# Half of the first loads on ScalarE's queue, every first LayerNorm block on VectorE, one filler product

## The chip, the cores and the metric

One Trainium2 chip, all 8 NeuronCores. Each core works on its own part of the batch and of the sequence, and no core exchanges anything with another. The metric is the device time of the slowest core, in microseconds (us). TensorE is the engine for matrix products; VectorE, ScalarE and GpSimd are the three engines for elementwise work; SyncE issues DMAs. In the profile they are PE (PEld for its weight loads), DVE, ACT, POOL and SP; an SPq row is an issue of a DMA on SyncE.

## The reference

The input is `hidden_states` with shape (4, 512, 512). The block is `x = x + mamba(layernorm(x))` and then `x = x + ffn(layernorm(x))`, all in fp32:

```python
proj = ln(x) @ W_in.T;  u, gate = split(proj)            # 512 -> 2 x 1024
u = silu(causal_conv(u, conv_w, 4 taps) + conv_b)
ts, B, C = rms(split(u @ W_x.T));  dt = softplus(ts @ W_dt.T + b_dt)
A = -exp(A_log)                                          # (1024, 16)
state = state * exp(dt * A) + dt * u * B                 # scan over the tokens
y = (sum_n state * C + u * D) * silu(gate);  x = x + y @ W_out.T
# ffn: 4-bit weights unpacked as scale * (w - (zero + 1)), silu(gate) * up, down
```

`_layernorm` subtracts the mean of the 512 features of a token and divides by the square root of the variance plus 1e-5.

## The kernel before, in words

A batch of 4 with 2 halves of the sequence each gives the 8 cores. A core loads 512 tokens: its own 256 and 256 of history (zeros for the first half). It computes u and dt for all 512, the outputs for its own 256. The tokens lie in four blocks of 128 on the partitions: `x_raw[:, t, :]`, t = 0 to 3, 256 KB each. Five programs, one for each engine, are written out by hand and meet at semaphores; each engine works in the order of its program, and a wait blocks all that stands behind it on that engine.

The change touches the start alone. The lines are those of the kernel before:

- **SyncE** issues the four blocks (L451), with `a_neg` (the logs of A, 64 KB) between the first and the second (L453), then the first weights (`wraw`, L459), the indices (L464), the taps (L467), and so on, all on one queue. Each block has a semaphore of its own.
- **VectorE** makes the statistics of block after block (L1160), in order. `norm_moments` aggregates them and adds epsilon (L73, L75). When the square root is there, `norm_apply` takes the reciprocal (L85), computes an offset -mean * rstd of four columns (L88), and normalises blocks 0, 1 and 2 in place (L91). Later it makes the low parts of the transposed x (L1165) and `xt_own` (L1168).
- **ScalarE** loads the table set of the exponential (L919), waits for the logs, makes A = -exp(A_log) (L921, L923), loads the table set of the square root (L924), and then, in this order: the high part of the first weights (`split_w(0)`, L930, waits for `wraw`), the square root (`norm_std`, L80), block 3 of the LayerNorm from the offset (`norm_apply_act`, L98), `split_w(1)`, and the four high parts of the transposed x (L949).
- **GpSimd** makes the low part of each weight block behind its high part (`rest_w`, L1395), and behind the first one small work on indices (L1423 to L1434).
- **TensorE** runs six warm-up products (L585), then transposes the blocks in the order 0, 3, 1, 2, four transposes each (L589); the transposes of the last block release the four feature groups to ScalarE. The projections follow (L51 to L53): every fp32 product is made as three products of high and low parts. The first one needs the high and the low part of the transposed x, and the low part of the weights. Later comes L672, the mean squares of the features behind the projection stage.

Behind these lie the scan over 32 groups of states and the feed-forward part. They are not changed.

Of the kernel before, what the change touches and what calls it, by code (L numbers as in the profile page):

```python
# [15 lines left out]
ALU = mybir.AluOpType  # L16
ACT = mybir.ActivationFunctionType

P = 128
# [7 lines left out]
TB, TM = L // P, OWN // P  # L27
# [28 lines left out]
class Norm:  # L56


    def __init__(self, sb, sem, stage, blocks, src, dst):
        self.blocks, self.src, self.dst = blocks, src, dst  # L60
        self.stats, self.mv = sb(f"{stage}_stats", [P, blocks, 6]), sb(f"{stage}_mv", [P, blocks, 2])
        self.var_e, self.std, self.rstd = (sb(f"{stage}_{n}", [P, blocks]) for n in ("var_e", "std", "rstd"))
        self.st_done, self.mv_done = sem(f"{stage}_st"), sem(f"{stage}_mv")
        self.ve_done, self.std_done = sem(f"{stage}_ve"), sem(f"{stage}_std")
        self.rstd_done, self.xn_done = sem(f"{stage}_rstd"), sem(f"{stage}_xn")
        self.offset = None


def norm_moments(dve, n):
# [13 lines left out]
def norm_apply(dve, n, blocks):  # L83
    dve.wait_ge(n.std_done, 1)
    dve.reciprocal(n.rstd[:, :], n.std[:, :]).then_inc(n.rstd_done, 1)  # L85
    dve.wait_ge(n.rstd_done, 1)
    if n.offset is not None:
        dve.scalar_tensor_tensor(out=n.offset[:, :], in0=n.mv[:, :, 0], scalar=-1.0, in1=n.rstd[:, :],  # L88
                                 op0=ALU.mult, op1=ALU.mult).then_inc(n.rstd_done, 1)
    for t in range(blocks):  # L90
        dve.tensor_scalar(n.dst[:, t, :], n.src[:, t, :], n.mv[:, t, 0:1], n.rstd[:, t:t + 1],  # L91
                          ALU.subtract, ALU.mult).then_inc(n.xn_done, 1)


def norm_apply_act(act, n, blocks, done):
    act.wait_ge(n.rstd_done, 2)
    for t in blocks:
        act.activation(n.dst[:, t, :], n.src[:, t, :], ACT.Identity, bias=n.offset[:, t:t + 1],  # L98
                       scale=n.rstd[:, t:t + 1]).then_inc(done, 1)


class Region:
# [15 lines left out]
def build(nc, x, live_in, w_in, conv_w, conv_b, w_x, w_dt, a_log, d_skip, group_mean, w_out,  # L118
# [54 lines left out]
    with ExitStack() as ctx:  # L173
        def sb(name, shape, dt=F32):
            return ctx.enter_context(nc.sbuf_tensor(name, shape, dt))

        def sem(name):
            return ctx.enter_context(nc.semaphore(name))


        ident, xr = sb("ident", [P, P]), sb("xr", [P, TM, H])
        a_neg, dsk, live = sb("a_neg", [P, DT, NS]), sb("dsk_sb", [P, DT]), sb("live_sb", [P, 1])
# [33 lines left out]
        gain, b_pad = at("gain", [P, RG, 4, OWN]), at("b_pad", [P, HB, NS, BLK])  # L216
# [20 lines left out]
        x_raw, xc = at("x_raw", [P, TB, H]), at("xc", [P, 2, L])  # L237
# [44 lines left out]
        tp, ip, fp = bank[4:8], bank[1:4], bank[0]  # L282
# [14 lines left out]
        member_p, x_sum_p = bank[7][:, 0:KH * PARTS3], bank[0][0:PARTS3, 0:OWN]  # L297

        norm1 = Norm(sb, sem, "ln1", TB, x_raw, x_raw)
        norm1.offset, xn_act = sb("ln1_offset", [P, TB]), sem("xn_act")  # L300
        norm2 = Norm(sb, sem, "ln2", TM, xr, xn)


        x_in = [sem(f"x_in{t}") for t in range(TB)]
        w_in_s = [sem(f"w_in_s{i}") for i in range(RAW)]
        index_in, a_in, conv_in, wx_in, rows_raw_in, late_in = (
            sem(n) for n in ("index_in", "a_in", "conv_in", "wx_in", "rows_raw_in", "late_in"))
# [138 lines left out]
        with nc.Block() as block:  # L446
            @block.sync
            def _(sp):

                for t in range(TB):  # L450
                    sp.dma_start(x_raw[:, t, :], x[:, t, :]).then_inc(x_in[t], 16)  # L451
                    if t == 0:
                        sp.dma_start(a_neg[:, :, :], a_log).then_inc(a_in, 16)  # L453

                def load_w(j):
                    if j >= RAW:
# [105 lines left out]
                for i in range(RQ, len(units)):  # L562
                    if i % UP == RQ % UP and i // UP + 1 < PAIRS:
                        p = i // UP + 1
                        sp.wait_ge(picked, gu_units(p - 2))
                        load_rows(p)
                    p, late = divmod(i - (AHEAD - UP + 3), UP)
# [12 lines left out]
            def _(pe):  # L580
# [2 lines left out]
                pe.wait_ge(pad_blank, 1)  # L583
                for _ in range(WARM_UP):
                    pe.matmul(fp, ident[:, :], b_pad[:, 0].rearrange("p n x -> p (n x)"), start=True, stop=True)  # L585
                for t, ready, count in ((0, norm1.xn_done, 1), (3, xn_act, 1), (1, norm1.xn_done, 2), (2, norm1.xn_done, 3)):
                    pe.wait_ge(ready, count)
                    for k in range(KH):
                        turned = pe.transpose(tp[k][:, P * t:P * (t + 1)], x_raw[:, t, P * k:P * (k + 1)], ident[:, :])  # L589
                        if t == 2:  # L590
                            turned.then_inc(tp_done, 1)

                def features(m):

# [287 lines left out]
                for f in range(FT):  # L882
# [7 lines left out]
                    for i, c0 in enumerate(gu_columns(f)):  # L890
# [9 lines left out]
                        if f % 2 == 0 and i == 0:  # L900
                            pe.wait_ge(offset_in[f // 2 % 2], 48 * (f // 4 + 1))
                        last = pe.matmul(gu[f % 2][0:r, i, :], offset_gu[:, f // 2 % 2, s], x_sum[:, :],
                                         start=False, stop=True)
# [12 lines left out]
            @block.scalar  # L916
            def _(act):

                act.preload_act_table_set(LN_EXP_SET)  # L919
                act.wait_ge(a_in, 16)  # L920
                act.activation(a_neg[:, :, :], a_neg[:, :, :], ACT.Exp).then_inc(a_exp, 1)  # L921
# [20 lines left out]

                split_w(0)
                norm_std(act, norm1)
                norm_apply_act(act, norm1, range(TB - 1, TB), xn_act)
                split_w(1)
                for k in range(KH):
                    act.wait_ge(tp_done, k + 1)
# [7 lines left out]
                for m in range(DT):  # L956
# [3 lines left out]
                    if m >= 2:  # L960
                        act.wait_ge(u_done, m - 1)
                    act.activation(xc[:, m % 2, :], ip[m % 3][:, :], ACT.Identity,  # L962
                                   bias=cb[:, m:m + 1], scale=cw[:, m, TAPS - 1:TAPS]).then_inc(xc_first, 1)
# [178 lines left out]
            def _(dve):  # L1142
# [16 lines left out]
                    dve.wait_ge(x_in[t], 16)  # L1159
                    dve.bn_stats(norm1.stats[:, t, :], x_raw[:, t, :]).then_inc(norm1.st_done, 1)  # L1160
                norm_moments(dve, norm1)
                norm_apply(dve, norm1, TB - 1)
                for k in range(KH):
                    dve.wait_ge(hi_done, k + 1)
                    dve.tensor_tensor(xt_lo[:, k, :], tp[k][:, :], xt_hi[:, k, :].bitcast(F32),  # L1165
# [3 lines left out]
                for m in range(DT):  # L1169
                    for j in range(TAPS - 1):  # L1170
# [3 lines left out]
                        else:  # L1174
                            dve.wait_ge(tap_step, m * (TAPS - 2) + j)
                        dve.scalar_tensor_tensor(  # L1176
                            out=xc[:, m % 2, s:], in0=ip[m % 3][:, 0:L - s],
# [423 lines left out]
```

## Time and profile before

| | us |
|---|---|
| Median of 3 runs | 284.89 |
| Lowest and highest | 284.44, 319.64 |
| The profiled execution | 285.83 |
| Its span, slowest core (7) | 284.1 |
| Spans of the 8 cores | 277.2 to 284.1 |

Busy shares of the span on core 7: TensorE 91%, VectorE 85%, GpSimd 76%, weight loads 65%, ScalarE 61%. A span runs from the first to the last instruction of a core; the time of an execution holds a little more than the span of its slowest core. Times within the trace count from the span's start on the core in question. A DMA row shows its issue; its landing is seen in the wait of whoever uses the data. A record of an engine that waits for a port is longer than its work. Idle time ahead of a row stands in square brackets, with what ended it.

### The profile page before, as it was taken

What the parts mean: (1) busy time and instruction counts of PE and PEld (TensorE: products, weight loads), DVE (VectorE), ACT (ScalarE), POOL (GpSimd) and SP (SyncE); (2) the same over time, 40 slices, a digit from 0 to 9 for tenths busy, and PEclk for the clock granted to TensorE, in tenths of its full rate; (3) what the DMA queues carried; (4) which work ended last, traced back from release to release, by engine and by line L of the source; (5) the groups of instructions that cost most, each with busy time, mean ns of one, the idle gap of its engine ahead of it and who ended that gap; (6) DMA issues with size and microseconds to landing.
All of it is one profiled execution on the core that took longest, in us unless ns stands there. A gap on an engine that the chain in (4) does not pass through costs nothing.

```text
span 284.1 us, 4760 instructions; the slowest of 8 cores (277.2 to 284.1 us)
## 1 busy us (share of the span) xinstructions
PE 259.9 (91%) x1630; PEld 183.8 (65%) x1630; DVE 241.7 (85%) x288; ACT 173.1 (61%) x366; POOL 217.0 (76%) x191
## 2 busy tenths in 40 slices
PE   6589998887899999999999799999999799999994
PEld 2378885534556656666666465656556589999992
DVE  3757788696999999999999989998979899989822
ACT  4377856796686767766778657886234445543421
POOL 2367968746999999999999996976234699999631
PEclk9959999989999999999999899999999999999999
DMA  5984230259920000000000000040055246542001
GB/s 79 326 177 143 76 102 11 64 107 309 426 83 0 2 0 1 2 0 2 1 2 1 0 2 1 2 148 18 21 149 151 84 129 168 153 134 75 31 0 74
DMA packets 12579, 23.12 MB, mean 81 GB/s; under 512 B 2666, under 2 KB 4122, under 8 KB 12428
## 3 DMA queue, kind: packets, MB, share of 16 engines
q1 hardware_dynamic: 12556, 22.83, 27.8%
q8 instruction: 13, 0.21, 0.3%
q14 instruction: 10, 0.08, 0.1%
HBM read 21.86 MB, written 0.96 MB: 80 GB/s over the span
## 4 chain that ended last, share of the span: by engine, by line
PE 46%; POOL 17%; issue 16%; DVE 14%; ACT 3%; DMA 2%; SPq 0%; POOLq 0%; DVEq 0%
POOL gain L1470 13%; PE bank L51 8%; PE bank L52 8%; PE bank L53 8%; PE bank L757 5%; PE bank L767 4%; PE bank L720 2%; DMA x_raw<-x 2%; PE bank L636 2%; PE bank L789 2%; DVE bank L1248 2%; POOL gain L1486 2%; PE bank L734 2%; DVE tail_dt L1226 1%; DVE e_hist L1236 1%
## 5 line engine op out<-in xcount | busy, mean ns | idle before, releaser
L1470 POOL TENSOR_TENSOR gain<-u,bb 128x1024 f32<-128x1024 f32 x32 | 75.5, 2362 | 0.3 <-DVE bank L1248 0.3
L1248 DVE TENSOR_TENSOR_SCAN bank<-bank,gain 128x1024 f32<-128x1024 f32 x32 | 73.2, 2289 | 0.6 <-POOL gain L1486 0.6
L757 PE MATMUL bank<-prod,ident 128*128 128x256 f32 x244 | 61.2, 393 | 0.0
L757 PEld LDWEIGHTS bank<-prod,ident 128*128 128x128 f32 x244 | 45.7, 194 | 13.7 <-issue 4.9
L1258 DVE TENSOR_TENSOR prod<-bank,cc 128x1024 f32<-128x1024 f32 x32 | 39.0, 1218 | 2.3 <-DVE bank L1248 0.5
L1031 ACT ACTIVATE bank<-late_dt,a_neg 128x255 f32<-128x255 f32 x96 | 39.7, 463 | 0.0
L720 PE MATMUL bank<-a_diag,tail_dt 32*128 32x512 f32 x128 | 35.6, 640 | 4.1 <-DVE e_hist L1236 3.7
L1478 POOL TENSOR_TENSOR e_hist<-e_hist,dtu_t 128x1024 f32<-128x1024 f32 x13 | 31.7, 2435 | 2.6 <-ACT e_hist L1018 2.4
L1018 ACT ACTIVATE bank<-bank 128x1024 f32<-128x1024 f32 x19 | 18.9, 1008 | 14.3 <-PE bank L720 14.2
L1529 POOL TENSOR_TENSOR wg_lo<-q,wg_hi 128x512 fp32r<-128x512 f32 (+1 forms) x14 | 17.3, 1250 | 10.9 <-ACT wg_hi L1103 10.8
L1236 DVE TENSOR_TENSOR e_hist<-bank,dtu_t 128x1024 f32<-128x1024 f32 x19 | 22.8, 1210 | 2.7 <-ACT bank L1018 2.6
L51 PE MATMUL bank<-xt_hi,wg_hi 128*128 128x256 f32 (+1 forms) x88 | 24.9, 283 | 0.0
L53 PE MATMUL bank<-xt_hi,wg_lo 128*128 128x256 f32 (+1 forms) x88 | 24.8, 282 | 0.0
L52 PE MATMUL bank<-xt_lo,wg_hi 128*128 128x256 f32 (+1 forms) x88 | 24.8, 282 | 0.0
L1176 DVE SCALAR_TENSOR_TENSOR xc<-bank,cw,xc 128x509 f32<-128x509 f32 (+2 forms) x24 | 18.0, 749 | 7.5 <-ACT xc L962 6.8
L734 PEld LDWEIGHTS bank<-e_hist,b_pad 128*32 128x32 f32 x512 | 13.0, 109 | 10.6 <-issue 6.3
L734 PE MATMUL bank<-e_hist,b_pad 128*32 128x128 f32 x512 | 17.3, 276 | 1.8 <-DVE e_hist L1236 1.8
L720 PEld LDWEIGHTS bank<-a_diag,tail_dt 32*128 32x128 f32 x128 | 9.7, 183 | 12.1 <-issue 11.8
L1395 POOL TENSOR_TENSOR win_lo<-wraw,win_hi 128x512 fp32r<-128x512 f32 x8 | 10.4, 1295 | 9.2 <-ACT win_hi L930 9.2
L51 PEld LDWEIGHTS bank<-xt_hi,wg_hi 128*128 128x128 f32 (+1 forms) x88 | 16.5, 187 | 1.3 <-issue 0.7
L636 PE MATMUL bank<-xt_own,wraw 128*128 128x256 f32 x64 | 17.0, 410 | 0.0
L52 PEld LDWEIGHTS bank<-xt_lo,wg_hi 128*128 128x128 f32 (+1 forms) x88 | 16.5, 187 | 0.8
(193 smaller groups left out, 570.0 us busy)
## 6 DMA issues: line engine op xcount, KB each, us to landing
wraw<-w_in SPq DMA_DIRECT2D x16, 256.0 KB, 3.9
q<-qw_gu SPq DMA_DIRECT2D x12, 256.0 KB, 3.6
bb<-bc_scratch SPq DMA_DIRECT2D x4, 512.0 KB, 8.2
cc<-bc_scratch SPq DMA_DIRECT2D x4, 512.0 KB, 12.0
wo<-w_out SPq DMA_DIRECT2D x1, 2048.0 KB, 17.3
q_late<-qw_gu SPq DMA_DIRECT2D x8, 256.0 KB, 3.5
q_late<-qw_d SPq DMA_DIRECT2D x6, 256.0 KB, 3.4
x_raw<-x SPq DMA_DIRECT2D x4, 256.0 KB, 6.8
```

The costliest lines, as they stand in the source:

```text
L51: pe.matmul(out, hi_l, hi_r, start=start, stop=False, **kw)
L52: pe.matmul(out, hi_l, lo_r, start=False, stop=False, **kw)
L53: return pe.matmul(out, lo_l, hi_r, start=False, stop=stop, **kw)
L720: last = pe.matmul(args_of(h)[:, 512 * i:512 * (i + 1)], tail_dt[r, d, P * tb:P * (tb + 1)], a_diag[r, d].rearrange("p n x -> p (n x)"), s ...
L734: last = pe.matmul(carry_tp[BLK * c:BLK * (c + 1), :], b_pad[:, tb, n, :], e_hist[(HB * d + tb) % RE][:, :, n, :], start=(tb == 0 and j == 0),
L757: last = pe.matmul(yp, ident[:, :], prod[:, s % RP, n, :], start=False, stop=(g4 == NG4 - 1 and n == count - 1))
L1031: done = act.activation(by_state[:, n, 1:], dt[d][:, HIST + 1:], ACT.Exp, scale=a_neg[:, d, 4 * g4 + n:4 * g4 + n + 1])
L1236: dve.tensor_tensor(product, args_of(h).rearrange("p (r n x) -> p r n x", r=2, n=NS), by_block, ALU.mult).then_inc(weighted_done, 1)
L1248: dve.tensor_tensor_scan(state[s % 2], state[s % 2], gain[:, s % RG].rearrange("p n t -> p (n t)"), 0.0, ALU.mult, ALU.add).then_inc(h_don ...
L1258: dve.tensor_tensor(prod[:, s % RP].rearrange("p n t -> p (n t)"), state[s % 2], cc[:, 4 * g4:4 * g4 + 4, :].rearrange("p n t -> p (n t)") ...
L1470: pool.tensor_tensor(gain[:, s % RG], dtu_o(d).unsqueeze(1).broadcast_to([P, 4, OWN]), bb[:, 4 * g4:4 * g4 + 4, :], ALU.mult).then_inc(dri ...
L1478: pool.tensor_tensor(product, product, by_block, ALU.mult).then_inc(pool_weighted, 1)
```

## The change

SyncE issues blocks 0 and 2 of x only. ScalarE issues blocks 1 and 3 and the logs of A, in this order, ahead of its first table load. The offset of the first LayerNorm is no longer computed, nor does ScalarE normalise block 3: VectorE normalises all four. TensorE transposes them in the order 0, 1, 2, 3 and runs one more product like those of the warm-up behind the last transpose; its result goes to bank 0, where nobody reads it, and the first product that uses that bank starts it anew.

```diff
--- before.py
+++ after.py
@@ -63,7 +63,6 @@
         self.st_done, self.mv_done = sem(f"{stage}_st"), sem(f"{stage}_mv")
         self.ve_done, self.std_done = sem(f"{stage}_ve"), sem(f"{stage}_std")
         self.rstd_done, self.xn_done = sem(f"{stage}_rstd"), sem(f"{stage}_xn")
-        self.offset = None
 
 
 def norm_moments(dve, n):
@@ -84,19 +83,9 @@
     dve.wait_ge(n.std_done, 1)
     dve.reciprocal(n.rstd[:, :], n.std[:, :]).then_inc(n.rstd_done, 1)
     dve.wait_ge(n.rstd_done, 1)
-    if n.offset is not None:
-        dve.scalar_tensor_tensor(out=n.offset[:, :], in0=n.mv[:, :, 0], scalar=-1.0, in1=n.rstd[:, :],
-                                 op0=ALU.mult, op1=ALU.mult).then_inc(n.rstd_done, 1)
     for t in range(blocks):
         dve.tensor_scalar(n.dst[:, t, :], n.src[:, t, :], n.mv[:, t, 0:1], n.rstd[:, t:t + 1],
                           ALU.subtract, ALU.mult).then_inc(n.xn_done, 1)
-
-
-def norm_apply_act(act, n, blocks, done):
-    act.wait_ge(n.rstd_done, 2)
-    for t in blocks:
-        act.activation(n.dst[:, t, :], n.src[:, t, :], ACT.Identity, bias=n.offset[:, t:t + 1],
-                       scale=n.rstd[:, t:t + 1]).then_inc(done, 1)
 
 
 class Region:
@@ -297,7 +286,6 @@
         member_p, x_sum_p = bank[7][:, 0:KH * PARTS3], bank[0][0:PARTS3, 0:OWN]
 
         norm1 = Norm(sb, sem, "ln1", TB, x_raw, x_raw)
-        norm1.offset, xn_act = sb("ln1_offset", [P, TB]), sem("xn_act")
         norm2 = Norm(sb, sem, "ln2", TM, xr, xn)
 
 
@@ -448,9 +436,8 @@
             def _(sp):
 
                 for t in range(TB):
-                    sp.dma_start(x_raw[:, t, :], x[:, t, :]).then_inc(x_in[t], 16)
-                    if t == 0:
-                        sp.dma_start(a_neg[:, :, :], a_log).then_inc(a_in, 16)
+                    if t % 2 == 0:
+                        sp.dma_start(x_raw[:, t, :], x[:, t, :]).then_inc(x_in[t], 16)
 
                 def load_w(j):
                     if j >= RAW:
@@ -583,12 +570,13 @@
                 pe.wait_ge(pad_blank, 1)
                 for _ in range(WARM_UP):
                     pe.matmul(fp, ident[:, :], b_pad[:, 0].rearrange("p n x -> p (n x)"), start=True, stop=True)
-                for t, ready, count in ((0, norm1.xn_done, 1), (3, xn_act, 1), (1, norm1.xn_done, 2), (2, norm1.xn_done, 3)):
-                    pe.wait_ge(ready, count)
+                for t in range(TB):
+                    pe.wait_ge(norm1.xn_done, t + 1)
                     for k in range(KH):
                         turned = pe.transpose(tp[k][:, P * t:P * (t + 1)], x_raw[:, t, P * k:P * (k + 1)], ident[:, :])
-                        if t == 2:
+                        if t == TB - 1:
                             turned.then_inc(tp_done, 1)
+                pe.matmul(fp, ident[:, :], b_pad[:, 0].rearrange("p n x -> p (n x)"), start=True, stop=True)
 
                 def features(m):
 
@@ -916,6 +904,9 @@
             @block.scalar
             def _(act):
 
+                for t in range(1, TB, 2):
+                    act.dma_start(x_raw[:, t, :], x[:, t, :]).then_inc(x_in[t], 16)
+                act.dma_start(a_neg[:, :, :], a_log).then_inc(a_in, 16)
                 act.preload_act_table_set(LN_EXP_SET)
                 act.wait_ge(a_in, 16)
                 act.activation(a_neg[:, :, :], a_neg[:, :, :], ACT.Exp).then_inc(a_exp, 1)
@@ -942,7 +933,6 @@
 
                 split_w(0)
                 norm_std(act, norm1)
-                norm_apply_act(act, norm1, range(TB - 1, TB), xn_act)
                 split_w(1)
                 for k in range(KH):
                     act.wait_ge(tp_done, k + 1)
@@ -1159,7 +1149,7 @@
                     dve.wait_ge(x_in[t], 16)
                     dve.bn_stats(norm1.stats[:, t, :], x_raw[:, t, :]).then_inc(norm1.st_done, 1)
                 norm_moments(dve, norm1)
-                norm_apply(dve, norm1, TB - 1)
+                norm_apply(dve, norm1, TB)
                 for k in range(KH):
                     dve.wait_ge(hi_done, k + 1)
                     dve.tensor_tensor(xt_lo[:, k, :], tp[k][:, :], xt_hi[:, k, :].bitcast(F32),
```

## Rows read from the trace of the kernel before

**Rows 1.** The page's first line, and core 5 in the view of the cores.
```profile
span 284.1 us, 4760 instructions; the slowest of 8 cores (277.2 to 284.1 us)
...
core 5: 281.3 us, clock 0.986
```

**Rows 2.** Order of time, columns: start us, us, engine. L672 on core 5, core 7.
```profile
50.24 0.67 PE L672 MATMUL bank<-feat_square,gmean 64*128 64x255 f32 x2 [0.89 <-DVE dt_bias L1211]
...
51.31 0.67 PE L672 MATMUL bank<-feat_square,gmean 64*128 64x255 f32 x2 [0.89 <-DVE dt_bias L1211]
```

**Rows 3.** Order of time, TensorE: core 5 (two rows), then core 7.
```profile
13.39 3.31 PE L589 MATMUL bank<-ident,x_raw 128*128 128x128 f32 x16 [3.21 <-DVE x_raw L91]
17.56 0.47 PE L51 MATMUL bank<-xt_hi,win_hi 128*128 128x512 f32 x1 [0.86 <-DVE xt_lo L1165]
...
12.99 2.99 PE L589 MATMUL bank<-ident,x_raw 128*128 128x128 f32 x16 [2.84 <-DVE x_raw L91]
16.84 0.77 PE L51 MATMUL bank<-xt_hi,win_hi 128*128 128x512 f32 x1 [0.86 <-DVE xt_lo L1165]
```

**Rows 4.** Tile x_raw on core 7: its issues (ns min/median/max), issue to landing.
```profile
L451 SPq DMA_DIRECT2D x_raw<-x x4: 381/429/429, 0.7 to 2.6; - x4
...
DMA to landing us min/median/max: 3.8/6.8/7.1
```

**Rows 5.** Order of time, core 7: VectorE, ScalarE and GpSimd ahead of the transposes.
```profile
4.62 0.69 DVE L1160 BATCH_NORM_STATS2 ln_stats<-x_raw 128x6 f32<-128x512 f32 x1 [1.26 <-DMA x_raw<-x]
4.81 0.31 ACT L921 ACTIVATE a_neg<-a_neg 128x128 f32<-128x128 f32 x1 [2.78 <-DMA a_neg<-a_log]
...
5.48 1.28 ACT L924 ACT_TABLE_LOAD   x1
...
8.37 2.03 DVE L1160 BATCH_NORM_STATS2 ln_stats<-x_raw 128x6 f32<-128x512 f32 x3 [3.05 <-DMA x_raw<-x]
...
10.39 0.63 ACT L930 ACTIVATE win_hi<-wraw 128x512 fp32r<-128x512 f32 x1 [3.63 <-DMA wraw<-w_in]
...
11.04 0.20 ACT L80 ACTIVATE ln_std<-ln_var_e 128x4 f32<-128x4 f32 x1
...
11.20 1.26 POOL L1395 TENSOR_TENSOR win_lo<-wraw,win_hi 128x512 fp32r<-128x512 f32 x1 [8.48 <-ACT win_hi L930]
11.28 0.18 DVE L85 RECIPROCAL ln_rstd<-ln_std 128x4 f32<-128x4 f32 x1 [0.27 <-ACT ln_std L80]
11.50 0.98 DVE L88 SCALAR_TENSOR_TENSOR ln_offset<-ln_mv,ln_rstd 128x4 f32<-128x4 f32 x1
...
12.40 1.45 DVE L91 TENSOR_SCALAR x_raw<-x_raw,ln_mv,ln_rstd 128x512 f32<-128x512 f32 x3
```

**Rows 6.** Stretches: length, engines' busy time, clock, DMA, GB/s. Core 7 twice, core 5.
```profile
13.00:14.00 1.00, 1.00 (x8) 1.00 (x9) 0.85 (x2) 0.85 (x2) 0.85 (x2) 0.88 0.98 270
20.00:21.00 1.00, 1.00 (x5) 0.81 (x4) 0.00 (x0) 0.41 (x1) 0.51 (x1) 0.71 0.48 182
...
17.00:18.00 1.00, 0.44 (x2) 0.43 (x3) 1.00 (x3) 1.00 (x3) 0.40 (x1) 0.88 1.10 189
```

**Rows 7.** The same view from 4 to 8 us: core 6, then core 7.
```profile
4.00:8.00 4.00, 4.00 (x6) 1.47 (x5) 2.34 (x4) 1.90 (x3) 0.00 (x0) 1.00 0.96 266
...
4.00:8.00 4.00, 4.00 (x7) 1.56 (x6) 0.69 (x1) 1.90 (x3) 0.00 (x0) 1.00 0.82 106
```

**Rows 8.** Order of time, core 7: two casts on VectorE, then GpSimd's run.
```profile
40.34 0.22 DVE L1193 CAST scale_hi<-scale_rows 126x128 fp32r<-126x128 f32 x1
47.17 0.96 DVE L1201 CAST offset_hi<-offset_rows 126x128 fp32r<-126x128 f32 x1
...
46.94 7.06 POOL L1412 TENSOR_TENSOR a_diag<-a_neg,ident 128x512 f32<-128x512 f32 x6
```

**Rows 9.** Order of time: warm-up records on core 7; first product on core 0.
```profile
7.83 2.31 PE L585 MATMUL bank<-b_pad,ident 128*128 128x512 f32 x5
...
15.50 0.47 PE L51 MATMUL bank<-xt_hi,win_hi 128*128 128x512 f32 x1 [1.18 <-DVE xt_lo L1165]
```

## The prediction

> **What bounds the kernel now.** I began with the cores, since the time is that of the slowest: core 7 spans 284.1 us, core 5 281.3, and the quickest 277.2 [rows 1]. Then I looked for where the cores part. The second product that writes the mean squares (L672) is a milestone behind the whole projection stage: it starts at 51.31 us on core 7 and 50.24 on core 5, and the first projection product starts at 16.84 and 17.56 [rows 2, 3]. On core 5 that is 32.68 us from one to the other, on core 7 34.47. From the milestone to the end of the span core 7 needs 232.8 us and core 5 231.1, so a core that gets there later ends later, nearly one for one. Everything in the change lies ahead of that first product, within 17 us of a 284 us span; nothing behind it is edited. So the question is by how much the first product moves on the slow cores, and at which clock it runs.
>
> Ahead of it lies one chain: block loads of x, statistics, moments, square root, reciprocal, normalise, transposes, split, product. On core 7 a block lands 3.8 to 7.1 us after its issue begins, the fourth, issued at about 2.6, at about 9.6 [rows 4]. VectorE waits 3.05 us for the second block, to 8.37, and runs the last three statistics back to back to 10.40, the square root follows at 11.04 and VectorE's normalising at 12.40 [rows 5]. TensorE sits idle for 2.84 us before the transposes (12.99) [rows 3], and its clock falls to 1.2 GHz inside them: the granted clock is 0.88 in 13 to 14, that is 0.24 us at half, so it fell at 13.76, and it is 0.71 in 20 to 21, so it came back at 20.58. Core 5, idle 3.21 us, has it back by 17.24 (0.88 in 17 to 18) [rows 3, 6]. Core 7's products from 16.84 to 20.58 ran at half clock; that is its extra 34.47 - 32.68 = 1.79 us.
>
> **The change part by part**, on core 7.
>
> **Loads.** SyncE spends 0.43 us on each block's issue [rows 4], and I count the logs of A like one more. With half of them on ScalarE's queue, blocks two and three are issued about 0.9 us earlier, the fourth 1.4 us (three issues at 0.43 and the starts between them), and so is everything behind them on SyncE: weights, indices, taps. Does earlier issue bring earlier data? From 4 to 8 us core 7's DMA engines are busy 0.82 of the time and move 106 GB/s, while core 6 gets 266 [rows 7]. Core 7's requests are out and unanswered, so issue is not what it lacks there; only the first two microseconds are its own to win. Bounds for the last landing: nothing gained, and the whole 1.4 us of issue. A gain beyond that would need two queues to draw faster than one; no row excludes it. I take 0.6, nearer the low end, because of the 106 GB/s: the last block lands at 9.0 instead of 9.6.
>
> The Trainium skill, page DMA: Bandwidth & Descriptors, section "Issuing engines are not separate DMA queues", says that transfers started by two engines share the same sixteen DMA engines and that a second issuer saves sequencer time only. By that rule 1.4 us is the most that this part can give; the sum with that value in full is the first rival below.
>
> **The logs of A move behind x.** This is the part that speaks against the change. Now they are second in SyncE's queue and land just behind block one: ScalarE takes them at 4.81, VectorE took block one at 4.62. ScalarE then does the exponential, the negation and a table load, and is through at 6.76, 1.95 us after they landed; 3.63 us idle until the first weights come covers that [rows 5]. Afterwards they are third in ScalarE's queue, behind blocks two and four, so they land at about 9.0 + 0.2 = 9.2. The same 1.95 us, now uncovered, end at 11.15. Queued behind on ScalarE in order: the split of the first weights (0.63) and the square root. The root starts at 11.15 + 0.65 = 11.80 against 11.04, although VectorE's variance is ready by 10.4. Who waits for the split is GpSimd: its low part (L1395, 1.26 us) starts 0.18 behind the split's end, so 11.96 to 13.22 instead of 11.20 to 12.46.
>
> **The offset goes.** It is recorded at 0.98 us, but not for its 4 columns: a reciprocal of the same size takes 0.18, and the offset ends at 12.48, 0.02 behind GpSimd's 12.46 [rows 5]. It stood waiting for GpSimd. Does the normalising, with a single tile as source, wait in the same way? Later in the trace a one-source cast takes 0.22 us with GpSimd idle, and 0.96 where it starts at 47.17 inside a run of GpSimd products of 7.06/6 = 1.18 us [rows 8]; it does wait. So the first normalising now takes up the wait that the offset had, and removing the offset gives nothing by itself. Bounds: 0 and 0.9 (12.40 - 11.50); I take 0. The first block is normalised at 13.22 + 0.45 = 13.67 and transposes start at 13.72, 0.73 later than now.
>
> **Fourth block on VectorE.** One more normalising, 1.45/3 = 0.48 us with its start-up, so the fourth is ready about 1.4 us after the first. At half clock sixteen transposes take 3.31 us (core 5), about 0.8 per block, so they hide it: 0. At full clock I put 0.1. ScalarE is freed of an operation it had time for: 0.
>
> **Filler.** Six such products are the twelve warm-up records; five records at full clock take 2.31 us, so one product (two records) is about 0.9 there and 1.8 at half clock [rows 9]. It fits the pause between transposes and first product at full clock (1.18 us on core 0), not at half clock (0.86) [rows 3, 9]. What it can give is the clock: core 7 paused 0.86 us after transposes that had begun at 12.99 and waited for the clock until 20.58; core 5's later transposes kept it busier and had it at 17.24. I take 17.24 for both.
>
> **Sum.** Core 5 needs 4.17 us from the first transpose to the first product, so core 7's operands are ready at 13.72 + 4.17 = 17.89; its transposes end at 17.03, the filler runs 0.2 us at half clock and (1.8 - 0.2)/2 = 0.8 at full, to 18.0. Milestone 18.0 + 32.68 = 50.7 against 51.31: 0.6 us less. Core 5 by the same steps starts its product at 18.4 instead of 17.56 and spans 282.1, still below core 7's 283.5. The profiled execution took 285.83 us, 1.7 more than its span, and the median of the runs is 284.89; taken from the median, 0.6 less is **284.3 us**.
>
> **Rivals.**
> First, early data (0.27): the last block and everything behind it come 1.4 us earlier, all that issue gives. Logs at 8.4, ScalarE through at 10.35, GpSimd's product ends at 12.4, transposes start at 12.9 as now, filler ends by about 17.4 at full clock. Milestone 50.1, 1.2 less: 283.6. For it: a backlog exists from 2.6 us on. Against it: the 106 GB/s.
> Second, two queues draw faster than one (0.10): x is in by about 7 us, the pause before the transposes stays below 2 us, and the clock never falls; product at 15.9, milestone 48.6, 2.7 less: 282.2. Against it: core 6 at 266 GB/s is already 0.96 busy.
> Third, slower (0.22): the clock stays at 1.2 GHz until 20.58, as now, and the filler stands in front of the products. Transposes end at 17.03, the filler at 18.8, and the products run at half clock for 1.8 us, losing 0.9. Milestone 18.8 + 32.68 + 0.9 = 52.4, 1.1 more: 286.0; with no gain in the landing 286.6. Its place is the filler in the 0.86 us pause; it decides once the transposes begin later than now and the fall is not undone by 17.3.
> Fourth, the loads are bound by memory and nothing lands earlier, the rest as forecast (0.11): 284.9, no change.
>
> **How the numbers follow.** The forecast has 0.30. Cases of both signs lie close together, and the forecast's own range is 283.8 to 284.8 (0.9 from the offset at most on one side, 0.5 of landing on the other). 282.2 to 286.6 reaches over all four rivals. Two per cent, about what a measurement of this kernel can tell from no change, is 5.7 us: a third of all that lies ahead of the first product, and no case comes near. Faster 0.02, same 0.96, slower 0.02.
>
> **What would show it.** The exponential of the logs (L921) starting at about 9 instead of 4.8, and the square root (L80) idle behind ScalarE, not behind VectorE's variance. The first normalising lasting about a microsecond and ending 0.5 us behind GpSimd's L1395. The last statistics ending 0.6 us earlier. The clock back at about 17.2 on cores where it fell. If the logs land before 7 us, the step on them is wrong and the time goes to 283 or below; if cores that kept their clock before lose it now, the quick cores close up to the slow ones, with no effect on the slowest.

## The result and the profile after

The changed kernel took 288.83 us in the median of four runs, the kernel before 288.08 in four (the three named above and a later one of 291.27). The ratio of the one to the other is 1.0112, 95% interval 1.006 to 1.0163: about 3 us slower, where 284.3 (0.6 less) was forecast. A second comparison (below) gives 1.0064, interval 1.0009 to 1.0118. In some executions of any kernel the cores of one die show a lower granted clock than the others and the time is longer: the ratios leave these out, the medians hold them (which is why the two above lie so close together), and two of the traces below, "logs last" and "two queues alone", are of such executions, so I read their times only up to the start of the transposes.

The view of the cores of the changed kernel (span, mean granted clock), to hold against [rows 1]:

```profile
core 1: 279.5 us, clock 0.992
...
core 3: 287.1 us, clock 0.970
core 4: 283.8 us, clock 0.980
...
core 7: 280.9 us, clock 0.986
```

Core 7 was the slowest before; now it is core 3. Its start, in order of time, beside [rows 5] and [rows 3]; most line numbers have moved (L1150 are the statistics, L912 to L915 the logs and the table load, L921 the split, L79 the root, L1385 GpSimd's low part, L87 the normalising, L576 the transposes, L579 the filler):

```profile
7.89 2.52 DVE L1150 BATCH_NORM_STATS2 ln_stats<-x_raw 128x6 f32<-128x512 f32 x4 [4.53 <-DMA x_raw<-x]
...
10.33 0.31 ACT L912 ACTIVATE a_neg<-a_neg 128x128 f32<-128x128 f32 x1 [6.90 <-DMA a_neg<-a_log]
...
10.87 0.17 DVE L74 TENSOR_SCALAR ln_var_e<-ln_mv 128x4 f32<-128x4 f32 x1
11.00 1.28 ACT L915 ACT_TABLE_LOAD   x1
...
12.30 0.63 ACT L921 ACTIVATE win_hi<-wraw 128x512 fp32r<-128x512 f32 x1
12.83 0.19 ACT L79 ACTIVATE ln_std<-ln_var_e 128x4 f32<-128x4 f32 x1
...
13.05 0.18 DVE L84 RECIPROCAL ln_rstd<-ln_std 128x4 f32<-128x4 f32 x1 [2.02 <-ACT ln_std L79]
13.10 1.26 POOL L1385 TENSOR_TENSOR win_lo<-wraw,win_hi 128x512 fp32r<-128x512 f32 x1 [10.39 <-ACT win_hi L921]
...
14.71 3.68 PE L576 MATMUL bank<-ident,x_raw 128*128 128x128 f32 x16 [4.55 <-DVE x_raw L87]
...
19.25 1.27 PE L51 MATMUL bank<-xt_hi,win_hi 128*128 128x512 f32 x1
```

The variance is ready at 11.04 (10.87 + 0.17). VectorE then waits 2.02 us for a root that takes 0.19, because ScalarE works in order and is still busy with the logs, which reached it at 10.33, and with the split behind them. Before, on core 7, that wait was 0.27. GpSimd's low part waited for the same split, 10.39 us in all. VectorE's first normalising ran into that low part: it starts at 13.27 and lasts 1382 ns, where the shortest of the four lasts 534.

```profile
L87 DVE TENSOR_SCALAR x_raw<-x_raw,ln_mv,ln_rstd x4: 534/536/1382, 13.3 to 15.5; 128x512 f32<-128x512 f32 x4
...
DMA to landing us min/median/max: 7.1/7.6/8.1
```

That is the tile x_raw on core 3: L87 with the durations of one in ns, and below it the time from issue to landing of the four blocks. All four took 7.1 to 8.1 us; on core 7 before, 3.8 to 7.1 [rows 4].

The milestone of core 3 (L660 here), in order of time, to hold against [rows 2]:

```profile
52.84 0.67 PE L660 MATMUL bank<-feat_square,gmean 64*128 64x255 f32 x2 [0.90 <-DVE dt_bias L1201]
```

And four stretches of core 3 in the view of [rows 6], with its columns (the granted clock is the third from the end):

```profile
13.00:14.00 1.00, 0.00 (x0) 0.00 (x0) 0.91 (x2) 0.54 (x2) 0.90 (x1) 0.89 1.07 260
20.00:21.00 1.00, 1.00 (x5) 0.83 (x4) 1.00 (x3) 0.98 (x3) 0.05 (x1) 0.70 0.99 320
61.00:62.00 1.00, 0.54 (x5) 0.06 (x1) 1.00 (x3) 0.98 (x2) 0.00 (x0) 0.78 0.64 115
68.00:69.00 1.00, 1.00 (x9) 0.34 (x8) 0.00 (x0) 0.38 (x1) 1.00 (x1) 0.80 0.95 344
```

By these shares the clock was at 1.2 GHz from 13.78 to 20.60, and again from 61.56 to 68.40. Core 7 before had a fall there too, from 61.54 to 64.96:

```profile
61.00:62.00 1.00, 1.00 (x4) 0.08 (x2) 1.00 (x3) 1.00 (x2) 0.00 (x0) 0.77 0.77 115
64.00:65.00 1.00, 1.00 (x4) 0.82 (x3) 1.00 (x2) 0.00 (x0) 1.00 (x2) 0.52 0.90 369
```

The slowest span grew by 3.0 us (287.1 - 284.1): 1.5 at the milestone (52.84 against 51.31) and 1.5 behind it, where the second fall lasts twice as long as the one of core 7.

One core is one draw, so from here on I read means over the eight cores of one execution, in us from each core's start, taken from the same rows of each core ("logs" is the start of their exponential, "variance" the end of the addition of epsilon, "low part ends" that of GpSimd's first weight block; the others are starts where nothing else is said):

| run | first stat. | last stat. ends | logs | variance | root | low part ends | transposes | first product | milestone | span |
|---|---|---|---|---|---|---|---|---|---|---|
| before | 4.57 | 9.33 | 5.01 | 9.95 | 10.15 | 11.62 | 12.16 | 15.52 | 48.43 | 279.9 |
| before, again | 4.41 | 9.45 | 4.98 | 10.07 | 10.27 | 11.70 | 12.23 | 15.43 | 48.38 | 280.5 |
| changed | 6.67 | 9.36 | 9.30 | 9.98 | 11.80 | 13.33 | 13.68 | 17.87 | 50.82 | 282.7 |
| changed, again | 7.03 | 9.70 | 9.69 | 10.32 | 12.19 | 13.72 | 14.06 | 18.07 | 51.20 | 282.3 |
| logs last, one queue | 4.58 | 8.88 | 8.45 | 9.49 | 10.95 | 12.48 | 13.02 | 16.76 | 50.96 | 283.7 |
| logs back on SyncE | 6.40 | 9.76 | 7.33 | 11.28 | 11.31 | 11.43 | 12.47 | 16.24 | 49.48 | 281.9 |
| two queues alone | 6.74 | 9.85 | 7.43 | 11.50 | 11.54 | 11.48 | 12.66 | 16.05 | 49.61 | 282.1 |
| changed, no filler | 7.03 | 9.67 | 9.63 | 10.29 | 12.13 | 13.66 | 14.00 | 17.67 | 51.10 | 284.0 |
| norm on VectorE alone | 4.57 | 9.22 | 5.11 | 9.84 | 10.08 | 11.51 | 11.85 | 15.46 | 49.12 | 280.9 |
| filler alone | 4.52 | 9.36 | 5.04 | 9.97 | 10.06 | 11.48 | 12.02 | 15.44 | 48.29 | 280.5 |
| root first | 4.41 | 9.46 | 4.96 | 10.08 | 10.11 | 12.28 | 11.21 | 15.61 | 48.79 | 280.4 |
| changed, logs' work behind | 6.94 | 9.64 | 12.32 | 10.25 | 10.29 | 12.45 | 11.34 | 15.93 | 48.88 | 281.3 |
| GpSimd held back | 4.49 | 9.38 | 5.09 | 10.00 | 10.03 | | 11.16 | 14.41 | 49.12 | 281.8 |
| the same, index work moved | 4.58 | 9.42 | 5.07 | 10.04 | 10.08 | | 11.17 | 14.40 | 47.20 | 279.3 |

Changed against before: the last statistics end at the same time, root +1.65, transposes +1.52, first product +2.35, milestone +2.39. "Logs last" and "two queues alone" take no part in the count of falls of the clock below. The milestone and span of "logs back on SyncE" are not read either: there the granted clock of cores 0 to 3 was 0.81 for about 6.5 us from 27 us on.

### The profile page after: what moved, and what is told of

It reads as the page before. It is cut to its first block, busy times and chain, and to the rows that moved or that the text cites. A ratio compares the mean times of both kernels' runs of the same rounds, so it can differ in the third digit from the quotient of the medians.

```text
span 287.1 us, 4763 instructions; the slowest of 8 cores (279.5 to 287.1 us)
## 1 busy us (share of the span) xinstructions
PE 262.0 (91%) x1632; PEld 184.5 (64%) x1632; DVE 242.0 (84%) x288; ACT 172.3 (60%) x365; POOL 216.7 (75%) x191
## 4 chain that ended last, share of the span: by engine, by line
PE 46%; POOL 17%; issue 16%; DVE 13%; ACT 3%; DMA 3%; ACTq 0%; POOLq 0%; DVEq 0%
POOL gain L1460 13%; PE bank L51 8%; PE bank L52 8%; PE bank L53 8%; PE bank L745 5%; PE bank L755 4%; DMA a_neg<-a_log 3%; PE bank L708 3%; PE bank L624 2%; PE bank L777 2%; DVE bank L1238 2%; POOL gain L1476 2%; PE bank L722 1%; DVE tail_dt L1216 1%; PE bank L576 1%
## 5 line engine op out<-in xcount | busy, mean ns | idle before, releaser
L708 PE MATMUL bank<-a_diag,tail_dt 32*128 32x512 f32 x128 | 36.3, 653 | 4.1 <-DVE e_hist L1226 3.7
L1385 POOL TENSOR_TENSOR win_lo<-wraw,win_hi 128x512 fp32r<-128x512 f32 x8 | 10.4, 1294 | 11.1 <-ACT win_hi L921 11.0
```

The source lines that it names most:

```text
L708: last = pe.matmul(args_of(h)[:, 512 * i:512 * (i + 1)], tail_dt[r, d, P * tb:P * (tb + 1)], a_diag[r, d].rearrange("p n x -> p (n x)"), s ...
```

## The experiments

**Is the difference there at all?** The kernel before once more:

> The kernel before itself, for a second trace of its eight cores. Means over the cores in the first trace: first block's statistics start at 4.57 us, the last end at 9.33, transposes start at 12.16, milestone L672 at 48.43. Theory A (late logs hold ScalarE, the clock falls on more cores) holds only if these repeat within 0.5 us; if the transposes here start at 13 or later, the trace of the changed kernel differed by chance. Ratio 1.00 by definition.

Every mean up to the milestone repeats within 0.16 us (ratio 0.9972, 0.9937 to 1.0006). And the changed kernel once more:

> The changed kernel itself, beside the others of this group on one chip, and for a second trace. Theory A: means over the cores as in its first trace, within 0.5 us: root at 11.8 us, transposes at 13.7, milestone at 50.8 (before 48.4), clock lost at the start on 5 or more of 8 cores, ratio 1.008 to 1.012. If chance put it there: transposes below 13, ratio below 1.005.

Ratio 1.0064 (1.0009 to 1.0118); root +1.92, transposes +1.83, milestone +2.82 against the second trace of before. The clock fell at the start on 7 of 8 cores in both traces of the changed kernel, on 2 and on 1 of 8 in those of the kernel before. Both intervals lie above 1, though the second ratio is a little under its forecast of 1.008: the loss is real.

**The logs alone.** The kernel before with the logs issued last:

```diff
                 for t in range(TB):
                     sp.dma_start(x_raw[:, t, :], x[:, t, :]).then_inc(x_in[t], 16)
-                    if t == 0:
-                        sp.dma_start(a_neg[:, :, :], a_log).then_inc(a_in, 16)
+                sp.dma_start(a_neg[:, :, :], a_log).then_inc(a_in, 16)
```

> The kernel before with one edit: SyncE issues the logs of A behind all four blocks of x. Theory A: exponential 3 to 4 us later than before, transposes in the mean 1.3 to 1.5 us later than the 12.16 of before, the clock lost at the start on more cores than 2, ratio 1.007 to 1.011. Theory B: less than 0.3 us later, ratio 1.00.

The median was 290.41 against 288.73 for the kernel before on that chip. There is no ratio with an interval for this run, nor for the other three measured beside it ("logs back", "two queues alone", "no filler"), so what they say is in their traces alone. Core 0, in order of time:

```profile
7.43 2.06 DVE L1159 BATCH_NORM_STATS2 ln_stats<-x_raw 128x6 f32<-128x512 f32 x3 [1.79 <-DMA x_raw<-x]
8.97 0.31 ACT L920 ACTIVATE a_neg<-a_neg 128x128 f32<-128x128 f32 x1 [6.94 <-DMA a_neg<-a_log]
...
11.47 0.19 ACT L80 ACTIVATE ln_std<-ln_var_e 128x4 f32<-128x4 f32 x1
11.69 0.18 DVE L85 RECIPROCAL ln_rstd<-ln_std 128x4 f32<-128x4 f32 x1 [1.58 <-ACT ln_std L80]
```

One DMA moved behind four others, and VectorE waits 1.58 us for the root though its last statistics end at 9.49. Transposes moved by 0.86 us in the mean, not by 1.3 to 1.5: 64 KB fewer stand in front of the blocks, and their statistics end 0.45 us earlier (8.88 against 9.33). From the variance to the root it is 1.46 us against 0.20. So late logs alone, on one queue, bring the wait about.

**The logs back, the rest of the change kept.** On the changed kernel:

```diff
                     if t % 2 == 0:
                         sp.dma_start(x_raw[:, t, :], x[:, t, :]).then_inc(x_in[t], 16)
+                        if t == 0:
+                            sp.dma_start(a_neg[:, :, :], a_log).then_inc(a_in, 16)
...
-                act.dma_start(a_neg[:, :, :], a_log).then_inc(a_in, 16)
```

> The changed kernel with one move undone: the logs of A are issued by SyncE behind block 0 again; blocks 1 and 3 stay on ScalarE's queue, all four blocks on VectorE, the filler stays. Theory A (the logs' exponential, negation and table load, 1.95 us, stand in ScalarE's order ahead of the first split and the root, and the logs now land last): the exponential starts below 6 us instead of 8.1 to 10.5, the root starts within 0.2 us of the variance, transposes start at 12.2 us in the mean of the cores instead of 13.7, ratio to the kernel before 1.00. Theory B (two queues slow the blocks themselves): logs early, but the last statistics still end at 8.2 to 10.5, transposes above 13, ratio above 1.005.

Median 288.74 against 288.73, which shows neither a gain nor a loss. Transposes at 12.47, near the 12.2 of theory A, but neither theory has the way there: the logs come at 7.33, not below 6, and the variance is ready only at 11.28, 1.5 us behind the last statistics instead of 0.6. Core 1 shows why:

```profile
9.45 1.29 DVE L1151 BATCH_NORM_STATS2 ln_stats<-x_raw 128x6 f32<-128x512 f32 x2 [0.89 <-DMA x_raw<-x]
10.31 0.63 ACT L922 ACTIVATE win_hi<-wraw 128x512 fp32r<-128x512 f32 x1
...
11.12 1.26 POOL L1386 TENSOR_TENSOR win_lo<-wraw,win_hi 128x512 fp32r<-128x512 f32 x1 [8.40 <-DMA gi<-g_idx]
11.18 1.22 DVE L74 TENSOR_SCALAR ln_var_e<-ln_mv 128x4 f32<-128x4 f32 x1
12.44 0.20 ACT L79 ACTIVATE ln_std<-ln_var_e 128x4 f32<-128x4 f32 x1 [1.50 <-DVE ln_var_e L74]
```

With the logs out of the way the first split is early (10.31; 12.30 on core 3 above), GpSimd's product starts at 11.12, 0.18 behind its end, and now the addition of epsilon, four columns, takes 1.22 us instead of 0.17: it ends 0.02 behind GpSimd's 12.38. The wait that the offset had [rows 5] moved forward by two instructions; it was not lost.

**The two queues alone.** The kernel before, blocks 1 and 3 issued by ScalarE:

```diff
-                    sp.dma_start(x_raw[:, t, :], x[:, t, :]).then_inc(x_in[t], 16)
...
+                    if t % 2 == 0:
+                        sp.dma_start(x_raw[:, t, :], x[:, t, :]).then_inc(x_in[t], 16)
...
+                for t in range(1, TB, 2):
+                    act.dma_start(x_raw[:, t, :], x[:, t, :]).then_inc(x_in[t], 16)
```

> The kernel before with one edit: blocks 1 and 3 of x are issued by ScalarE, the logs stay second on SyncE's queue. My sum: the last statistics end 0.6 us earlier than before (8.4 to 10.8), ratio 0.998. Memory-bound loads: no earlier, ratio 1.00. Theory B: the first block lands later (statistics start above 5.5 us instead of 4.0 to 5.6) and the last no earlier, ratio up to 1.005.

Median 289.38 against 288.73. Theory B's signs in the trace are here: the first statistics start at 6.74 instead of 4.57, the last end at 9.85, no earlier than before. Four blocks that travel together land together, and VectorE has four statistics to make at the end, where it had one or two. Alone this costs half a microsecond of transposes, which goes through the same collision as in the run above: the addition of epsilon takes the wait, and the offset, no longer beside GpSimd's product, takes 0.16 us where it took 0.98 [rows 5]. Core 0:

```profile
11.12 1.17 DVE L75 TENSOR_SCALAR ln_var_e<-ln_mv 128x4 f32<-128x4 f32 x1
...
12.78 0.16 DVE L88 SCALAR_TENSOR_TENSOR ln_offset<-ln_mv,ln_rstd 128x4 f32<-128x4 f32 x1
```

In the changed kernel the late blocks are not the main cost: its statistics end at 9.36 and 9.70, against 9.33 and 9.45. But the second queue has a share in it through the logs. Last on one queue they reach ScalarE at 8.45, third on ScalarE's queue at 9.30 and 9.69, and the transposes start at 13.02 in the one case, at 13.68 and 14.06 in the other.

**The order on ScalarE.** The changed kernel, loads untouched, the logs' work (table load, wait, exponential, negation) moved behind the root, and the root ahead of the first split:

```diff
-                act.preload_act_table_set(LN_EXP_SET)
-                act.wait_ge(a_in, 16)
...
                 act.preload_act_table_set(SQRT_SET)
...
+                norm_std(act, norm1)
                 split_w(0)
-                norm_std(act, norm1)
+                act.preload_act_table_set(LN_EXP_SET)
+                act.wait_ge(a_in, 16)
...
                 split_w(1)
```

> The changed kernel, loads, VectorE and filler as they are, with ScalarE's order alone altered: root, first split, and only then the logs' table load, exponential and negation, ahead of the second split. Theory A (the order on ScalarE is the cost, not the landing of the data): root within 0.1 us of the variance at about 10.0, transposes at about 11.1 in the mean instead of 13.7, first product near 15.6, ratio 0.996 to 1.000. If the loads from two queues are the cost: ratio stays above 1.005.

Root at 10.29 with the variance at 10.25, transposes at 11.34 instead of 14.06, milestone at 48.88 instead of 51.20. Core 4, beside core 3 above:

```profile
11.06 0.17 DVE L74 TENSOR_SCALAR ln_var_e<-ln_mv 128x4 f32<-128x4 f32 x1
11.27 0.20 ACT L79 ACTIVATE ln_std<-ln_var_e 128x4 f32<-128x4 f32 x1 [7.83 <-DVE ln_var_e L74]
...
13.30 0.31 ACT L933 ACTIVATE a_neg<-a_neg 128x128 f32<-128x128 f32 x1
```

The data land as late as in the changed kernel; what stands in front of the root does not. The edit makes two moves. What the second is worth by itself the run "root first" shows against "norm on VectorE alone": transposes 0.64 us earlier (11.21 against 11.85), the first product not at all (15.61 against 15.46). Here the transposes gain 2.72 and the first product 2.14, so most of it is the logs' work. That settles theory A against the loads, in the trace. The time does not: the ratio, 1.0048 (0.9991 to 1.0105), lies above the forecast of 0.996 to 1.000, and its interval holds both 1 and the changed kernel's 1.0064. The slowest span of its profiled execution, 285.8 us on core 5, had its clock fall twice behind 56 us, which is not in this stage. That the order on ScalarE lengthens the whole execution is thus shown up to the milestone, and argued from there on.

**The norm alone.** The kernel before without the offset, all four blocks on VectorE (the change's edits in those places):

> The kernel before with one edit: no offset, all four blocks normalised by VectorE. Forecast: the first normalising takes up the offset's wait for GpSimd's product and ends 0.45 to 0.5 us behind it, transposes start within 0.1 us of the kernel before, ratio 1.00. Rival (the offset itself cost 0.9 us): transposes 0.9 us earlier, ratio 0.997.

Ratio 0.9988 (0.9960 to 1.0016). Transposes start 0.34 us behind GpSimd's low part, against 0.54 with the offset: a gain of 0.2 us of the 0.9 on record, or 0.3 in their start (11.85 against 12.16), where at most 0.1 was forecast. None of it is left at the first product (15.46 against 15.52 and 15.43), and the milestone came 0.7 us later (49.12), with the clock down at the start on 5 of 8 cores. One trace does not say whether that is the edit's doing. On core 0 the four normalisings last 2.58 us, where three at 0.48 took 1.45:

```profile
10.49 1.26 POOL L1393 TENSOR_TENSOR win_lo<-wraw,win_hi 128x512 fp32r<-128x512 f32 x1 [7.77 <-ACT win_hi L929]
10.61 0.18 DVE L85 RECIPROCAL ln_rstd<-ln_std 128x4 f32<-128x4 f32 x1 [0.27 <-ACT ln_std L80]
10.82 2.58 DVE L91 TENSOR_SCALAR x_raw<-x_raw,ln_mv,ln_rstd 128x512 f32<-128x512 f32 x4
12.09 2.76 PE L588 MATMUL bank<-ident,x_raw 128*128 128x128 f32 x16 [2.23 <-DVE x_raw L91]
```

**Who comes first.** The same, and the root ahead of the first split (`norm_std` and `split_w(0)` change places):

> As the run of the norm on VectorE alone, and ScalarE takes the square root ahead of the first split, so that VectorE reaches its normalising before GpSimd's product can start. If the wait for GpSimd is a lock of a port that the first comer holds: the first block is normalised about 1.0 us earlier and transposes start at about 11.1 us in the mean, but a later block then waits 1.2 us for GpSimd and the first product moves by less than 0.5 us. If GpSimd never held VectorE up: transposes as before.

Transposes at 11.21, first product at 15.61 against 15.43, ratio 0.9967 (0.9933 to 1.0), as the first forecast has it. Core 1, with the durations of its four normalisings (ns min/median/max) in the last row:

```profile
11.47 2.91 DVE L91 TENSOR_SCALAR x_raw<-x_raw,ln_mv,ln_rstd 128x512 f32<-128x512 f32 x4
11.92 1.27 POOL L1393 TENSOR_TENSOR win_lo<-wraw,win_hi 128x512 fp32r<-128x512 f32 x1 [9.20 <-ACT win_hi L929]
...
12.07 0.66 PE L588 MATMUL bank<-ident,x_raw 128*128 128x128 f32 x4 [2.19 <-DVE x_raw L91]
...
13.52 2.82 PE L588 MATMUL bank<-ident,x_raw 128*128 128x128 f32 x12 [0.80 <-DVE x_raw L91]
...
L91 DVE TENSOR_SCALAR x_raw<-x_raw,ln_mv,ln_rstd x4: 535/542/1536, 11.5 to 13.8; 128x512 f32<-128x512 f32 x4
```

VectorE gets its first block through; GpSimd gets in between, the second normalising lasts 1.54 us and ends behind GpSimd's 13.19, and the last two stand behind it.

**The filler.** The changed kernel without it, and the kernel before with it:

> The changed kernel without the filler product. If the filler costs (it stands in front of the first product where the clock is low): first products 0.3 to 0.9 us earlier on those cores, ratio 1.005. If it does nothing: first product and clock as in the changed kernel, ratio 1.011. If it helps the clock: half clock from about 13.7 to 20.6 on more cores than 2, ratio 1.015.

> The kernel before with one edit: the filler product behind the last transpose. Transposes as before (12.2 us in the mean). Theory (the filler keeps TensorE busy in the pause and shortens a fall): where the clock falls at the start it is back after 3.4 us, not 6.8; first product no later than before on cores at full clock, ratio 0.996 to 1.000. Rival (filler delays the first product at half clock by up to 0.9 us and shortens nothing): stretches of 6.8 us, ratio 1.002.

In time neither tells: the first has a median of 290.82 against 288.73, the second a ratio of 0.9991 (0.9925 to 1.0056). In the clock they differ. Of falls that began between 12 and 16 us, the five traces without a filler have 15, of which 4 lasted 3.4 us and 11 lasted 6.8 or more; the seven with it have 29, of which 24 lasted 3.4 and 5 lasted 6.8. These counts pool kernels that differ in other things too. The pairs that differ in the filler alone point the same way: the changed kernel has 9 short falls of 14 with it and 1 of 4 without, the kernel before 3 of 3 with it and 1 of 3 without. On the kernel before the first products start no later for it: 15.44 against 15.43. It goes with shorter falls; it does not prevent one.

**A version that goes around both waits.** All blocks on VectorE, root first, filler, GpSimd held until the last block is normalised, and its index work moved from before its second low part to behind its third (SyncE's next two weight loads go ahead of the index store):

```diff
+                pool.wait_ge(norm1.xn_done, TB)
                 rest_w(0)
...
-                pool.wait_ge(w_rest, 1)
+                rest_w(1)
...
```

> Meant to beat both kernels: the kernel before with all four blocks on VectorE, the root ahead of the first split, the filler, and GpSimd held back until the last block is normalised; its index work goes behind the third weight block and SyncE's two weight loads ahead of the index store. If the lock of the port costs what I think: transposes at about 11.1 us in the mean instead of 12.16, first product 0.7 to 1.0 us earlier, the clock lost at the start on 0 to 2 cores for 3.4 us each, ratio 0.995. If GpSimd becomes the bound (its low parts of the first weights come 1.9 us later than the first normalised block): first product as before, ratio 1.00.

The first product came 1.0 us earlier, as summed, and the milestone 0.7 us later; ratio 1.0053 (1.0000 to 1.0106). TensorE waits on core 0, from 13 to 50 us (us, times, longest):

```profile
PE bank L51 <- POOL win_lo L1394: 1.7, 1, 1.7
```

From 17.34 us on GpSimd works there without a pause, so the index work that I had put behind its third weight block (19.95 to 22.43) delayed the fourth. Moved into its idle time behind the fifth `u_lo`:

> The run that held GpSimd back (all blocks on VectorE, root ahead of the split, filler), where TensorE waited 1.73 us for the low part of a later weight block; here GpSimd's index work goes behind its fifth u_lo, into 2.2 us that it sat idle, and SyncE's index store and hot load behind the weight loads. If GpSimd's load was the only thing in the way: first product at 14.4 us, milestone 33.0 behind it at 47.4 (before 48.4), ratio 0.995. If the low parts of the weights still come too late: TensorE waits on L1394 again and the milestone stays above 48.4.

Milestone 47.20, 1.2 us ahead of the kernel before, one fall at the start in eight cores, mean span 279.3 against 279.9 and 280.5. On core 3 the low parts start behind VectorE's last block and TensorE never waits for VectorE between blocks:

```profile
9.63 1.92 DVE L91 TENSOR_SCALAR x_raw<-x_raw,ln_mv,ln_rstd 128x512 f32<-128x512 f32 x4
...
10.23 2.03 PE L588 MATMUL bank<-ident,x_raw 128*128 128x128 f32 x16
11.79 2.52 POOL L1394 TENSOR_TENSOR win_lo<-wraw,win_hi 128x512 fp32r<-128x512 f32 x2 [9.08 <-DVE x_raw L91]
```

Its ratio is 0.9970 (0.9930 to 1.0009), on the chip on which the changed kernel has 1.0064 (1.0009 to 1.0118). It beats the changed kernel, the two intervals meeting only at their ends; against the kernel before the trace says 1.2 us at the milestone and the time does not say more than "not slower".

## Why the prediction was wrong

The mechanism that I named as speaking against the change is the one that decided. The sum around it failed in four steps: when the data land, how far behind them the logs land, how long the clock stays low, and which core's path counts. In the mean of the cores the root moved by 1.65 us and the transposes by 1.52 (1.92 and 1.83 in the second pair of traces), where the sum has 0.76 and 0.73. On core 3, against the forecast for the slowest core, the transposes are 1.0 us late (14.71, not 13.72), the first product 1.25 (19.25, not 18.0), the milestone 2.1 (52.84, not 50.7), and the span 3.6 (287.1, not 283.5).

**The loads (taken: the last block 0.6 us earlier, bounds 0 and 1.4).** On core 3 the fourth block landed by 1.2 + 8.1 = 9.3 us. On core 7 before it was 2.6 + 7.1 = 9.7 (the prediction says 9.6), so 0.4 earlier, and 0.3 later than the 9.0 forecast. But the last statistics end at 10.41, against 10.40, since the first block, too, arrived only at 7.9 and VectorE had four statistics to make behind it. In the mean they end at 9.36 against 9.33. What I had not thought of is the first block, on which the head start of VectorE rests: it lands 2.1 us later. The likely reason is that the two queues move blocks 0 and 1 side by side. The Trainium skill (DMA: Bandwidth & Descriptors, "Issuing engines are not separate DMA queues") says that transfers started by different engines interleave on the same sixteen DMA engines and that only issue time is saved; I had used the second half of it and not the first. The traces agree with it: four blocks within 7.1 to 8.1 us of their issue, and 0.4 us of the 1.4 saved.

**The logs (taken: 0.2 us behind the last block).** The 1.95 us of work came out at 1.97 (10.33 to 12.30), and all that stood behind it on ScalarE and GpSimd followed as written. The landing did not: the logs, issued at 1.67, reach ScalarE at 10.33, 1.0 us behind the last block. Against a forecast of 9.2 they are 1.1 us late (0.3 from the blocks, 0.8 from the logs), and so are, within 0.1, the root (12.83 against 11.80) and the transposes (14.71 against 13.72).

**The filler and the clock (taken: back at 17.24).** This was one case read as a rule. Core 3 started its transposes at 14.71, had the filler, and got the clock back at 20.60; core 4 at about 20.0. (On the other five cores on which it fell the fall lasted 3.4 us.) From the first product to the milestone core 3 needed 33.59 us, not 32.68. The third rival named just this, with 286.0 to 286.6, and it priced the filler's own delay and the slow products; the term that it lacked is the later landing. It is the case that came nearest, and the range should have reached beyond it.

**Which core is the slowest.** I summed core 7 and said that the quick cores would close up "with no effect on the slowest". Before, six or seven of eight cores kept their clock; in the changed kernel one did. The time is the maximum of eight, and the load of x is uneven in every trace (core 6 at 266 GB/s beside core 7 at 106, [rows 7]), with other cores behind in other executions. Core by core, the milestone of the changed kernel is 1.2 to 5.3 us later on six of the eight, and 0.5 and 1.6 earlier on cores 5 and 7, the two slow ones of before; in the second pair of traces it is 0.6 to 5.4 later on all eight. Core 7, which the sum followed, gained by luck more than forecast, since its data came early in this execution (last statistics end at 8.48, where they ended at 10.39), and others took its place. The rest of the profiled execution's excess, 1.5 us behind the milestone, goes with the fall of 6.8 us at 61.56 on core 3, where core 7 had one of 3.4. The second trace of the changed kernel has no fall there on any core, and the second of the kernel before has five cores with at least one between 54 and 75 us; I could not tie them to the change, and what starts them stays open.

**Right:** the offset gives nothing like its 0.9 us (0.2 measured where 0 was taken), since the normalising takes up its wait; the fourth block on VectorE is hidden (on core 1, at full clock, transposes to first product 3.19 us against 3.13); the root idle behind ScalarE; within 2%.

## What to carry to other kernels

A transfer that moves to another queue moves its consumer, too: ask which in-order engine will meet the data late and what stands behind it there. Here 64 KB of logs, whose result nobody needed for 20 us more, held the square root for about 1.7 us. Work with slack belongs behind the critical instruction in an engine's order, not only behind it in a queue. And an instruction of four columns that lasts a microsecond where the same kind takes 0.2 elsewhere is likely waiting for another engine; look who would inherit the wait before counting its removal as a gain.

## What the runs showed of the hardware

- A VectorE instruction can stand still until a GpSimd instruction is through. The addition of epsilon, four columns, took 1.22 us beside GpSimd's 1.26 (0.17 without it), the offset 0.98 (0.16 without it), the first normalising 1.38 instead of 0.53; a reciprocal of the same four columns took 0.18 beside the same GpSimd product. GpSimd also came in between two normalisings and made the second last 1.54 us. The Trainium skill (SBUF — State Buffer, "SBUF: two separate sides") calls the port that the two share an exclusive lock: of GpSimd's instruction and a VectorE one in a two-port mode or with two SBUF inputs, the one that starts first keeps it for the whole instruction. These rows agree for GpSimd as the first comer; no row here shows its product held up by VectorE, as it starts 0.18 us behind its split in either order.
- Two queues started together delayed the first of four blocks by 2.1 us and brought the last 0.4 us earlier at best.
- In the twelve traces counted, the clock fell to 1.2 GHz at the start on all 27 cores on which TensorE had stood idle for 2.67 us or longer just ahead of its transposes, and on 17 of the 69 on which it had idled less. The stretches lasted 3.4 or 6.8 us, and once 10.2; with one product of 0.9 us in the pause behind the transposes 24 of 29 were short, without it 4 of 15.
